# Three buffers for slot masks and left factors, and the next batch's maxima made inside the batch before, in a graph attention stage

### What does this kernel compute?

```python
h = (x @ W).reshape(n, NHEAD, OUT_FEATS)             # 4 heads of 64
h_l = (a_l * h).sum(-1)
h_r = (a_r * h).sum(-1)
e = h_l[row] + h_r[col]
e = jnp.where(e > 0, e, ALPHA * e)
m = jax.ops.segment_max(e, row, num_segments=n)
ex = jnp.exp(e - m[row])
denom = jax.ops.segment_sum(ex, row, num_segments=n)
att = ex / (denom[row] + 1e-16)
msg = att[:, :, None] * h[col]
out = jax.ops.segment_sum(msg, row, num_segments=n)
```

### What was edited?

`in_row_t` and `left` get three buffers. ScalarE copies the next batch's `h_r` after the second group of the present batch; TensorE turns it ahead of the sums of the third group, and spreads the left factors and turns the maxima ahead of those of the fourth; VectorE makes the next batch's maxima after the fourth group's messages, the masks within the first group and the left copies within the first two. Each batch on VectorE begins with the slot steps, then the row steps of the batch before. SyncE asks for a batch's indices one step earlier.

```diff
-            in_row_t = sb(s2, "in_row_t", [P, SW], BF16)
+            in_row_t = sb(s2, "in_row_t", [P, RING, SW], BF16)
-            left = sb(s2, "left", [P, GP, 3 * HEADS], BF16)
+            left = sb(s2, "left", [P, RING, GP, 3 * HEADS], BF16)
@@ sync
+                stage(0, 0)
                 def step(i, u):
-                    wait(sp, f"gathered{u}", i * 16 * BT)
-                    sp.dma_start(indices[:, u, :], ...)
+                    if exists(n + 1):
+                        stage(*following(i, u))
@@ scalar
+                keep_hr(0, 0)
                 def step(i, u):
-                    wait(act, f"gathered{u}", (i + 1) * 16 * BT)
-                    wait(act, "hr_turned", n)
-                    act.activation(hr_kept[:]..., ACT.Copy)
-                    if exists(n - 1):
-                        scales(n - 1)
                     wait(act, "below_made", n + 1)
...
                         act.activation(in_row[:, g * GT:(g + 1) * GT, :]..., ps_turned[:], ACT.Copy)
+                        if g == 0 and exists(n - 1):
+                            scales(n - 1)
                         for k in range(VT, GT):
...
+                        if g == 1 and exists(n + 1):
+                            keep_hr(*following(i, u))
@@ vector
                 def step(i, u):
                     n = i * RING + u
-                    group_maxima(i, n, u)
+                    slot_steps(n, u)
                     if exists(n - 1):
                         row_steps(n - 1)
-                    slot_steps(n, u)
+                    j, w = following(i, u)
                     for g in range(GP):
+                        messages(n, u, g)
+                        if g == GP - 1 and exists(n + 1):
+                            group_maxima(j, n + 1, w)
                         if exists(n - 1):
                             add_sums(n - 1, g)
-                        messages(n, u, g)
                         if exists(n + 1):
-                            copy_left(n + 1, g)
-                    if exists(n + 1):
-                        row_masks(n + 1)
+                            if g == 0:
+                                row_masks(n + 1, w)
+                            if g < 2:
+                                copy_left(n + 1, w, 2 * g)
+                                copy_left(n + 1, w, 2 * g + 1)
@@ tensor
                     for g in range(GP):
                         if g + 1 < GP:
-                            turn_in_row(g + 1)
+                            turn_in_row(n, u, g + 1)
+                        if g == 2 and exists(n + 1):
+                            turn_hr(n + 1)
+                        if g == 3 and exists(n + 1):
+                            spread_left(n + 1, following(i, u)[1])
+                            turn_top(n + 1)
                         wait(pe, "in_row_kept", n * GP + g + 1)
```

More of the change, by code:

```diff
@@ L1026, in exists, with following @@
                 return not isinstance(n, int) or 0 <= n < NP
+            def following(i, u):
+                return (i, u + 1) if u + 1 < RING else (i + 1, 0)
             def heads_of(u):
@@ L1032, in _, with stage @@
             def _(sp):
+                def stage(i, u):
+                    wait(sp, f"gathered{u}", i * 16 * BT)
+                    sp.sem_inc(waits_passed, 1)
+                    sp.dma_start(indices[:, u, :], columns[:, bass.ds(i * RING + u, 1), :].rearrange("p a k -> p (a k)")).then_inc(S[f"indices_staged{u}"], 16)
+                stage(0, 0)
                 def step(i, u):
                     n = i * RING + u
-                    wait(sp, f"gathered{u}", i * 16 * BT)
-                    sp.sem_inc(waits_passed, 1)
-                    sp.dma_start(indices[:, u, :], columns[:, bass.ds(n, 1), :].rearrange("p a k -> p (a k)")).then_inc(S[f"indices_staged{u}"], 16)
+                    if exists(n + 1):
+                        stage(*following(i, u))
                     wait(sp, "in_group_made", n - RING + 1)
@@ L1062, in scales, with keep_hr @@
                     act.activation(scale[:], delta[:], ACT.Exp).then_inc(S["scale_made"], 1)
+                def keep_hr(i, u):
+                    wait(act, f"gathered{u}", (i + 1) * 16 * BT)
+                    wait(act, "hr_turned", i * RING + u)
+                    act.activation(hr_kept[:].rearrange("p k h g -> p g k h"), heads_of(u)[:, :, :, HD].rearrange("p (g k) h -> p g k h", g=GP), ACT.Copy).then_inc(S["hr_copied"], 1)
+                keep_hr(0, 0)
                 def step(i, u):
@@ L1066, in step @@
                     heads = heads_of(u)
-                    wait(act, f"gathered{u}", (i + 1) * 16 * BT)
-                    wait(act, "hr_turned", n)
-                    act.activation(hr_kept[:].rearrange("p k h g -> p g k h"), heads[:, :, :, HD].rearrange("p (g k) h -> p g k h", g=GP), ACT.Copy).then_inc(S["hr_copied"], 1)
-                    if exists(n - 1):
-                        scales(n - 1)
                     wait(act, "below_made", n + 1)
@@ L1099, in block_number, with row_masks, copy_left @@
                     return dve.value_load(block_of[0:1, bass.ds(g, 1)], min_val=0, max_val=NT - 1)
-                def row_masks(n):
+                def row_masks(n, u):
                     wait(dve, "ranks_in", n * 16 + 16)
[L1103 to L1107, removed]
+                    wait(dve, "left_spread", n - RING + 1)
+                    wait(dve, "in_row_turned", (n - RING + 1) * GP)
+                    dve.tensor_scalar(in_row_t[:, u, :], ranks[:], iota_p[:], None, ALU.is_equal).then_inc(S["in_row_t_made"], 1)
+                def copy_left(n, u, g):
                     b = block_number(n * GP + g)
                     if g == 0:
-                        wait(dve, "left_spread", n)
-                    dve.tensor_copy(left[:, g, :], left_parts[:, bass.ds(b, 1), :, :].rearrange("p a q h -> p (a q h)")).then_inc(S["left_copied"], 1)
+                        wait(dve, "left_spread", n - RING + 1)
+                    dve.tensor_copy(left[:, u, g, :], left_parts[:, bass.ds(b, 1), :, :].rearrange("p a q h -> p (a q h)")).then_inc(S["left_copied"], 1)
                 def group_maxima(i, n, u):
@@ L1189, in step @@
                     n = i * RING + u
-                    group_maxima(i, n, u)
+                    slot_steps(n, u)
                     if exists(n - 1):
                         row_steps(n - 1)
-                    slot_steps(n, u)
+                    j, w = following(i, u)
                     for g in range(GP):
+                        messages(n, u, g)
+                        if g == GP - 1 and exists(n + 1):
+                            group_maxima(j, n + 1, w)
                         if exists(n - 1):
                             add_sums(n - 1, g)
-                        messages(n, u, g)
                         if exists(n + 1):
-                            copy_left(n + 1, g)
-                    if exists(n + 1):
-                        row_masks(n + 1)
+                            if g == 0:
[3 more added lines that the diff above has]
+                                copy_left(n + 1, w, 2 * g + 1)
                 for g in range(GP):
-                    copy_left(0, g)
-                row_masks(0)
+                    copy_left(0, 0, g)
+                row_masks(0, 0)
                 dve.memset(acc[:], 0.0).then_inc(S["acc_cleared"], 1)
+                group_maxima(0, 0, 0)
                 turns(dve, step)
@@ L1214, in _, with spread_left @@
             def _(pe):
-                def step(i, u):
-                    n = i * RING + u
+                def spread_left(n, u):
                     wait(pe, "in_row_t_made", n + 1)
@@ L1220, in step, with turn_hr @@
                     for t in range(BT):
-                        ins = pe.matmul(ps_left[:, t].rearrange("p q h -> p (q h)"), in_row_t[:, t * P:(t + 1) * P], left[:, t // GT, :], start=True, stop=True)
+                        ins = pe.matmul(ps_left[:, t].rearrange("p q h -> p (q h)"), in_row_t[:, u, t * P:(t + 1) * P], left[:, u, t // GT, :], start=True, stop=True)
                     ins.then_inc(S["left_spread"], 1)
+                def turn_hr(n):
                     wait(pe, "hr_copied", n + 1)
@@ L1227, in step, with turn_top @@
                     ins.then_inc(S["hr_turned"], 1)
+                def turn_top(n):
                     wait(pe, "in_group_made", n + 1)
+                    wait(pe, "below_made", n)
                     for k in range(GT):
@@ L1231, in step, with turn_in_row @@
                     ins.then_inc(S["top_turned"], 1)
-                    wait(pe, "extras_made", n + 1)
[L1234 to L1241, removed]
+                def turn_in_row(n, u, g):
+                    wait(pe, "in_row_kept", n * GP + g)
+                    for k in range(GT):
+                        t = g * GT + k
+                        ins = pe.transpose(ps_turned[:, k * P:(k + 1) * P], in_row_t[:, u, t * P:(t + 1) * P], identb[:])
```

(11 more changed lines are left out.)

### What does the profiler show before the change?

The page is one execution under the profiler, slowest core; times in us unless marked ns, Lnnn a source line. Parts: engine busy times, 40 slices in busy tenths (PEclk is TensorE's granted clock), DMA queues, the critical chain, the costliest instruction groups (busy, mean ns, idle before and its releaser), DMA issues. The chain is left out here.

```text
span 4349.3 us, 68500 instructions
## 1 busy us (share of the span) xinstructions
PE 2554.7 (59%) x15059; PEld 2018.6 (46%) x15059; DVE 3092.3 (71%) x8003; ACT 1980.1 (46%) x6009; POOL 2099.0 (48%) x2038
## 2 busy tenths in 40 slices
PE   0011157453666666666666666666666437999996
PEld 0011124232444444444444444444444337999996
DVE  7998987746666666666666666666666756888885
ACT  3000012252554555445554455554545445777774
POOL 0000000005777777777777777777777271222221
PEclk9975578676777777777777777777777558999998
DMA  2000000004444444444444444444444236777775
GB/s 74 0 0 0 0 29 28 15 0 135 130 131 131 129 129 127 134 128 129 127 127 132 128 129 128 128 132 129 127 129 128 76 139 191 211 209 217 210 210 163
DMA packets 257521, 502.29 MB, mean 115 GB/s; under 512 B 57260, under 2 KB 163574, under 8 KB 256704
## 3 DMA queue, kind: packets, MB, share of 16 engines
q0 software_dynamic: 107616, 268.44, 23.0%
q1 hardware_dynamic: 140896, 222.28, 16.0%
q10 hardware_dynamic: 8960, 11.04, 0.8%
HBM read 452.74 MB, written 54.33 MB: 117 GB/s over the span
## 5 line engine op out<-in xcount | busy, mean ns | idle before, releaser
L1054 POOL DMA_INDIRECT rows<-table,indices x1808 | 1808.4, 1000 | 1557.9 <-DMA indices<-columns 1008.4
L1250 PE MATMUL ps_sum<-rows,keys 128*128 128x265 f32 x3616 | 1122.5, 462 | 248.8 <-ACT rows L1082 243.7
L1250 PEld LDWEIGHTS ps_sum<-rows,keys 128*128 128x128 f32 x3616 | 781.4, 228 | 486.9 <-ACT rows L1082 213.2
L1082 ACT ACTIVATE rows<-rows 128x64 f32<-128x64 f32 x3616 | 908.1, 338 | 0.0
L1117 DVE TENSOR_TENSOR_SCAN ps_hr<-lane_breaks,ps_hr 16x512 f32<-16x512 f32 x113 | 137.5, 1217 | 473.2 <-PE ps_hr L1226 468.2
L1178 DVE SCALAR_TENSOR_TENSOR acc<-acc,scale,part 128x65 f32 x1808 | 399.5, 283 | 66.5 <-DVE part L1171 17.8
L1675 POOL DMA_INDIRECT sums<-acc,token_i x112 | 179.4, 1601 | 552.0 <-DVE acc L1750 525.3
L1238 PE MATMUL ps_turned<-identb,in_row_t 128*128 128x128 bf16 x1808 | 232.3, 269 | 290.1 <-DVE rows L1140 209.2
L1078 ACT ACTIVATE keys<-ps_turned 128x512 f32<-128x512 bf16 x452 | 265.4, 587 | 264.0 <-PE ps_turned L1238 263.3
L1171 DVE TENSOR_TENSOR part<-ps_sum,scale 128x260 f32<-128x260 f32 x452 | 193.8, 429 | 240.0 <-issue 238.7
L1238 PEld LDWEIGHTS ps_turned<-identb,in_row_t 128*128 128x128 bf16 x1808 | 154.7, 118 | 408.4 <-DVE rows L1140 169.5
(11 more groups left out here) (346 smaller groups left out, 3951.9 us busy)
## 6 DMA issues: line engine op xcount, KB each, us to landing
acc<-in_L_ffn_W_dram SPq DMA_DIRECT2D x112, 1024.0 KB, 5.5
ranks<-ranks_kept SPq DMA_DIRECT2D x113, 512.0 KB
rows<-table,indices POOLq DMA_INDIRECT x1808
acc<-in_slots SPq DMA_DIRECT2D x56, 258.0 KB
table<-acc ACTq DMA_DIRECT2D x49, 130.0 KB, 1.9
X<-in_x_dram SPq DMA_DIRECT2D x6, 1024.0 KB
breaks_kept<-breaks SPq DMA_DIRECT2D x4, 1024.0 KB, 7.1
lane_breaks<-breaks_kept SPq DMA_DIRECT2D x113, 32.0 KB
```

What stands on the lines that cost most here:

```text
L1054: pool.indirect_dma_start(rows[:, u, t, 0:TW], None, table, bass.IndirectOffsetOnAxis(indices[:, u, t:t + 1], 0)).then_inc(S[f"gathered{u} ...
L1082: act.activation(heads[:, t, h, 0:HD], heads[:, t, h, 0:HD], ACT.Copy, scale=heads[:, t, h, HD:HP]).then_inc(S["last_messages_made"], 1)
L1250: ins = pe.matmul(ps_sum[:, g, 0:TW + HEADS + 1], in_row[:, g * GT + k, :], rows[:, u, g * GT + k, 0:TW + HEADS + 1], start=(k == 0), stop ...
```

### How fast was the old version?

| what | value |
|---|---|
| time, median of 3 runs | 4349.92 us (4349.77 to 4352.87) |
| profiled execution, own time | 4351.1 us |
| its span in the trace | 4349.3 us |
| VectorE (DVE) busy | 3092.3 us, 71% |
| TensorE (PE) busy | 2554.7 us, 59% |
| GpSimd (POOL) busy | 2099.0 us, 48% |
| ScalarE (ACT) busy | 1980.1 us, 46% |
| mean granted TensorE clock | 0.787 |

### What happened to the run time?

The kernel needs nearly the same time, 0.27% more.

The changed kernel took 4361.09 us, median of 11 executions (4354.56 to 4369.19), against 4349.71 us before (4346.04 to 4352.87): 11.4 us slower, ratio 1.0027, 95% interval 1.0018 to 1.0036. The profiled execution took 4360.33 us, its span is 4358.5 us.

The account below looks back on a forecast made before the run. The prediction took GpSimd's gathers to bound the attention stage, so the shorter batch brings zero: 4349.9 + 5 (stretched gathers) + 2 (end) = 4357 us, range 4330 to 4384.

Parts of the forecast that it names:

- Gathers bound: Attention stage: GpSimd issues all 1808 gathers with no wait longer than 0.3 us and needs 20.9 us a batch.
- the large term: Attention stage: gain from a batch's shorter latency on VectorE, ScalarE and TensorE, which GpSimd doesn't wait for; zero.
- A buffer still comes free in time: Three row buffers: the new order still frees one some 10 us before GpSimd wants it.
- Stretching by multiplies: Gathers starting just ahead of a VectorE message multiply take 1.65 us; 0.8 us a batch for 0.76, +5 us, 25 either way.
- The end, +2 us: Last batch's hr copy to last sum, 30.6 us before: two groups of the previous batch now lie behind it, perhaps 2 us.
- The way to the other side: Multiplies fall beside the gathers, 35 of 85 us of stretching goes, 4315 us; faster by over 0.2% given 0.24.

Follow-up runs that it names:

- second trace: The changed kernel run and profiled once more with nothing altered: 4360.43 us, median of 10, ratio to before 1.0023.

### Why was the prediction right, and where its sizes were off?

The measured outcome, 11.4 us slower (4349.7 to 4361.1 us), has this cause: in this stage 1808 indirect gathers, issued by GpSimd without a wait, set the pace, so the shorter batch that the change makes is hidden, and the new order lets VectorE stretch the gathers by 5.8 us more (8.3 in a second trace) and makes the end 1.7 us longer (1.1). The rest of the 9.2 and 10.9 us between the spans lies in stages that the change doesn't touch, 2.0 and 1.0 us of it before the first gather; that part isn't explained. All this is measured against one trace of the kernel before, whose own scatter isn't known.

**Gathers bound, so the large term is zero.** Right. The median gather took 953 ns, and each but the first began about 0.30 us after the end of the one before, in the kernel before and after. By occupancy over the whole program VectorE (71%) looks like the bound and GpSimd (48%) doesn't; over 1033 to 3371 us GpSimd is busy 1791.9 of 2338 us, the most of all, and its gaps are all issue. In 2359.1 us for 113 batches a batch takes 20.9 us, as was said, though by a product that gives 20.8 (16 x 1.3). The Trainium skill, page "Perfetto Trace Analysis", section "Identifying the Most-Contended Engine", goes by the highest occupancy for these engines; this trace agrees once it is taken by stage. With half of the gathers replaced by one plain transfer the new order took 3989.5 us and the old 4298.2 (one execution each): there the change saves 2.8 us of 20.5 in a batch, 308.7 us in all, and none of it is to be had at 20.9 us of gathers a batch. It also shows how near the two limits stood: 20.5 us of compute latency under 20.9 of gathers.

**A buffer still comes free in time.** Right: no gather of the changed kernel waited longer for the sums than the 0.30 us of its issue. The 10 us of reserve were an estimate, and the trace bears it out. In the changed kernel a batch's first gather began 9.3 to 12.7 us after the last sum of the batch three before, 10.4 in the median; in the kernel before it was 16.5 to 20.1 us. One such pair, 11.3 us apart:

```profile
2007.19 1.96 PE L1285 MATMUL ps_sum<-rows,keys 128*128 128x265 f32 x8
...
2020.45 1.25 POOL L1063 DMA_INDIRECT rows<-table,indices  x1 [0.30 <-issue]
```

**Stretching by multiplies: +5 us, by the estimate 0.8 us a batch instead of 0.76.** Right in size. What the gathers took above 953 ns each, their excess, went from 85.3 to 91.2 us, and 91.2 / 113 = 0.81 us: +5.8 us by the durations. But the step from 0.76 to 0.8 us a batch was an estimate without working, given as 25 us either way, so that it came so near is luck. The traces show what moved. A stretched gather can be put down to its cause by its end. A gather that met a multiply ended 0.82 to 0.84 us after the multiply's end, one whose end met a mask ended 0.12 us after the mask's. Sorted so, the multiplies cost 53.5 us in 242 gathers before and 58.5 us in 175 after (60.1 in the second trace), the masks 30.0 and 29.0; the remaining 1.8 and 3.7 us are about what was lost by gathers that ended 0.82 to 0.84 us after one of the additions to `acc` (`scalar_tensor_tensor`, 128x65, two operands in SBUF): 36 gathers and 1.7 us before, 85 and 3.8 us after. So of the 5.8 us about 5 come from the multiplies and 2 from these additions, and the masks give 1 back. Before, the multiplies of a batch followed each other at 2.5 to 2.7 us, close to two gathers of 1.257 us, so that after a first long hit the next were short; the new order spaces them unevenly (3.8, 3.5 and 2.2 us) and there are fewer hits, each longer (334 ns against 221).

```profile
3338.71 1.64 POOL L1054 DMA_INDIRECT rows<-table,indices  x1 [0.30 <-issue]
3338.82 0.69 DVE L1185 TENSOR_TENSOR rows<-rows 128x512 f32<-128x512 f32 x1
...
3344.05 0.68 DVE L1185 TENSOR_TENSOR rows<-rows 128x512 f32<-128x512 f32 x1
3344.54 1.04 POOL L1054 DMA_INDIRECT rows<-table,indices  x1 [0.30 <-issue]
```

The lines are from the timeline of the kernel before: a long hit, then in the same batch, in step, a short one. Two changes bear on whether the position counts. With the multiplies replaced by a reduction of nearly equal length (678 ns for 686) the excess of both orders is about equal (37.1 and 36.4 us), so with the multiplies the difference of 5.8 us goes. The changed order is then 7.4 us faster, not 11.4 slower, but most of that turn is the end of the old order, 8.2 us longer than with the multiplies. With only the order of sums and messages put back the excess is 86.2 us and the time 4356.1, against 4361.1 and 4360.4 in two measurements of the changed kernel. Sorted in the same way, the multiplies' part rose there, to about 67 us, and the masks' fell to about 16: the places of the masks count as well as those of the multiplies.

**What the prediction left out.** It named the multiply alone as what stretches. The additions to `acc` do too, by about 45 ns each time. The masks (`in_row_t`, 0.75 us, bf16) cost 30 us of the 85, so the price of the multiplies is 54 us and not nearly all. This did no harm to the sum, but it did to the forecast of the runs without multiplies, which saved 37 and 56 us where 72 to 77 were expected. In the old order 8.2 us of what the gathers saved came back at the end, where the compute engines had fallen 9.3 us behind. The prediction also had no term for the stages that the change doesn't touch, in which 1.7 and 1.5 us of the two traces' longer spans lie.

**The end, +2 us.** Right: from the last batch's `h_r` copy to the last sum it took 30.6 us before and 32.4 after (31.8 in the second trace). Two groups of the batch before lie behind that copy now.

**The way to the other side, 35 us less stretching.** It did not happen; no order that was run with the multiplies and all 1808 gathers in place had less than 85 us.

### What carries over to other kernels?

Ask of the engine that issues the transfers whether it ever waits before counting on a shorter compute chain: a row of idle time that is all issue, at the same 0.3 us each, is a bound even at 77% busy. Then ask how far below it the next limit lies. Here it lay 0.4 us a batch below in the old order (20.5 us of latency under 20.9 of gathers) and 3.2 in the new (17.7), so by these numbers faster gathers would be worth up to 0.4 us a batch alone, and more only together with this reordering. And when a GpSimd gather is the bound, look at the VectorE instructions that stretch it, though VectorE isn't the bound: with a reduction of the same 512 elements in place of the multiply, at 678 ns for 686 and without the weights, the two orders took 37 and 56 us less.

### What did the runs show of the hardware?

A gather has two moments at which VectorE can hold it up. One is about 0.12 us after its start. In the kernel before, each of the 325 gathers with the fp32 multiply (two operands in SBUF) running at that moment took over 0.96 us; those that met no mask end 0.84 us after the multiply, and 0.953 - 0.84 is 0.11 us. With the reduction there (one operand in SBUF, and 8 elements written instead of 512) none of 216 gathers in the changed order was stretched, and 33 of 248 in the old order, by 0.05 us each, all of which ended 0.82 to 0.84 us after an addition to `acc`. Nor did a gather meet a hold-up from the 1.2 us scans, which read one operand from PSUM.

The multiply doesn't always win. At that moment it held 175 of 238 gathers in the changed kernel and 198 of 243 with the sums put back. Of the 63 others of the changed kernel 52 met a multiply that had begun within the last 0.005 us. With the sums put back 44 of the 45 others met one that had begun within 0.05 us of the gather's own start. Of 93 such meetings outside the masks 49 gathers were held and 44 not; what decides isn't shown. Where the gather wasn't held the multiply took up to 0.75 us instead of 0.69, as here, with the sums put back:

```profile
1139.68 0.74 DVE L1200 TENSOR_TENSOR rows<-rows 128x512 f32<-128x512 f32 x1
1139.70 0.95 POOL L1063 DMA_INDIRECT rows<-table,indices  x1 [0.30 <-issue]
```

The other moment is near the gather's end: the bf16 mask, with one SBUF operand, holds up both, and a gather caught at its end ends 0.12 us after the mask. From the changed kernel:

```profile
1042.71 0.75 DVE L1120 TENSOR_SCALAR in_row_t<-ranks,iota_p 128x2048 bf16<-128x2048 bf16 x1
1043.00 1.28 POOL L1063 DMA_INDIRECT rows<-table,indices  x1 [0.30 <-issue]
```

Here the mask ends at 1043.46 and the gather at 1044.28, 0.82 us later: caught at its start. The Trainium skill, page "SBUF — State Buffer", section "SBUF: two separate sides", describes one pair of ports that VectorE and GpSimd lock in turn, taken by a VectorE instruction in a two-port mode, or with two SBUF inputs against a GpSimd instruction that reads SBUF. The traces agree: the multiply holds up only the start of a gather, the mask both, and the additions to `acc` (two SBUF operands, 0.28 us) the start too. In the changed kernel none of 202 gathers was stretched that met a multiply only from 0.2 us after their start on and no mask. All 76 were that met neither multiply nor mask at their start and an addition to `acc` that ended 0.145 to 0.23 us after it, and they ended 0.82 to 0.83 us after the addition:

```profile
1113.23 0.88 DVE L1193 SCALAR_TENSOR_TENSOR acc<-acc,scale,part 128x65 f32 x4
1113.91 1.02 POOL L1063 DMA_INDIRECT rows<-table,indices  x1 [0.31 <-issue]
```

The same page (section "A bandwidth-pool intuition that's wrong (but worth ruling out)") says that a blocked transfer goes on about 115 ns after VectorE's end; here a gather caught at its end was over 119 ns after the mask's end in the median.
